# Attention probabilities turned by block transposes and transfers inside SBUF, modulation on ScalarE, a new order in a slot

**Trace summary.** The page is one execution under the profiler, slowest core; times in us unless marked ns, Lnnn a source line. Parts: engine busy times, 40 slices in busy tenths (PEclk is TensorE's granted clock), DMA queues, the critical chain, the costliest instruction groups (busy, mean ns, idle before and its releaser), DMA issues.

```text
span 575.6 us, 12359 instructions
## 1 busy us (share of the span) xinstructions
PE 545.6 (95%) x4515; PEld 425.9 (74%) x4515; DVE 408.3 (71%) x969; ACT 342.7 (60%) x1301; POOL 156.5 (27%) x149
## 2 busy tenths in 40 slices
PE   1999999989999999999999999999999999999677
PEld 1677776777778778777778777777777877787555
DVE  5755666668788777777778777777778665777593
ACT  1715676556666677665556567666556666677531
POOL 3131001123332223333333223323333111312245
PEclk9899999999999999999999999999999999999879
DMA  8641143012333333443333333343332212122313
GB/s 250 241 147 38 36 150 93 19 58 74 108 120 111 111 108 110 129 132 129 100 107 117 120 108 98 127 132 129 110 97 95 86 58 72 42 93 89 111 38 109
DMA packets 53603, 60.46 MB, mean 105 GB/s; under 512 B 5976, under 2 KB 30616, under 8 KB 53544
## 3 DMA queue, kind: packets, MB, share of 16 engines
q1 hardware_dynamic: 53272, 59.57, 31.6%
q0 software_dynamic: 160, 0.07, 0.0%
q10 hardware_dynamic: 112, 0.03, 0.0%
HBM read 38.63 MB, written 21.02 MB: 104 GB/s over the span
## 4 chain that ended last, share of the span: by engine, by line
PE 91%; DVE 4%; ACT 2%; DMA 1%; POOL 1%; issue 1%; ACTq 0%; DVEq 0%
PE bank_b L302 31%; PE bank_a L302 30%; PE bank_t L377 10%; PE score L360 6%; PE bank_y L388 6%; PE bank_y L395 3%; PE score L369 1%; DMA yT<-in_mask_BxS_ff_dram 1%; PE bank_t L339 1%; DVE probsT L815 1%; PE bank_a L449 1%; PE bank_t L302 1%; POOL zT_lo L717 1%; POOL res L713 1%; DVE y L843 1%
## 5 line engine op out<-in xcount | busy, mean ns | idle before, releaser
L579 ACT ACTIVATE probs<-score,neg_max 128x128 f32<-128x128 f32 x512 | 180.3, 381 | 0.0
L579 ACT ACTIVATION_READ_ACCUMULATOR probs<-score,neg_max 128x1 f32 x512 | 113.2, 221 | 0.0
L681 POOL TENSOR_TENSOR rstd<-var,minus_half 128x1 f32<-128x1 f32 (+1 forms) x37 | 27.6, 745 | 236.0 <-DVE var L775 184.7
L377 PE MATMUL bank_t<-ident,probs 128*128 128x128 f32 x512 | 79.2, 277 | 5.0 <-DVE probsT L815 4.3
L810 DVE TENSOR_REDUCE neg_max<-score 128x4 f32<-128x512 f32 x128 | 79.3, 680 | 2.8 <-PE score L369 2.6
L377 PEld LDWEIGHTS bank_t<-ident,probs 128*128 128x128 f32 x512 | 60.2, 140 | 28.2 <-issue 9.3
L686 POOL TENSOR_TENSOR v<-v,mask_tab 128x512 f32<-128x512 f32 x32 | 42.1, 1316 | 129.8 <-DVE v L804 129.8
L585 ACT ACTIVATE probsT<-bank_t 128x512 f32<-128x512 f32 x64 | 38.0, 594 | 63.5 <-PE bank_t L377 63.5
L597 ACT ACTIVATE hT_hi<-late 128x512 fp32r<-128x512 f32 x30 | 19.0, 633 | 88.0 <-DVE late L867 88.0
L815 DVE COPY probsT<-bank_t 128x512 f32<-128x512 f32 x64 | 44.2, 691 | 24.5 <-PE bank_t L377 24.5
L302 PE MATMUL bank_a<-zT_hi,wq_hi 128*128 128x512 f32 x128 | 54.1, 422 | 0.0
(11 more groups left out here) (163 smaller groups left out, 1079.5 us busy)
## 6 DMA issues: line engine op xcount, KB each, us to landing
late<-z_dram SPq DMA_DIRECT2D x152, 64.0 KB, 1.9
z<-in_x_dram SPq DMA_DIRECT2D x32, 256.0 KB, 2.8
res<-in_x_dram SPq DMA_DIRECT2D x32, 256.0 KB, 3.0
out_dram<-res SPq DMA_DIRECT2D x32, 256.0 KB, 2.0
z_dram<-late SPq DMA_DIRECT2D x28, 256.0 KB, 2.0
z_dram<-z_blocks SPq DMA_DIRECT2D x20, 256.0 KB, 2.0
late<-in_L_cond_emb_w_dram SPq DMA_DIRECT2D x2, 2048.0 KB, 8.0
z_turns<-z_dram SPq DMA_DIRECT2D x40, 64.0 KB, 1.9
```

Source lines behind the costliest of these rows:

```text
L377: last = nc.tensor.transpose(bank_t[:, cols], probs[h][:, cols], ident[:, :])
L579: last = act_fn(probs[h][:, cols], score[h][:, cols], ACT.Exp, bias=neg_max[:, s % 2, c:c + 1], accum_out=exp_sum[:, s % 2, c:c + 1])
L681: nc.gpsimd.tensor_tensor(rstd[:, cols], var[:, cols], minus_half[:, cols], ALU.pow).then_inc(rstd_done, count)
```

**Old kernel.**

- median of 3 runs: 575.45 us
- the profiled execution: its own time, its span: 577.51 us, 575.6 us
- TensorE busy: 545.6 us, 95%
- VectorE busy: 408.3 us, 71%
- ScalarE busy: 342.7 us, 60%
- DMA engines, from 200 to 300 us: share 0.36, 118 GB/s
- VectorE busy, from 200 to 300 us: 77.11 us
- ScalarE busy, from 200 to 300 us: 63.41 us
- four transfers of 64 KB z_turns<-z_dram, issue on the sync engine: 1.73 us (at 300.79 us)
- one STREAM_TRANSPOSE of 128x512, VectorE, mean: 712 ns

**Task.**

```
def layer_norm(x, w, b):
    m = jnp.mean(x, axis=-1, keepdims=True)
    v = jnp.var(x, axis=-1, keepdims=True)
    return (x - m) / jnp.sqrt(v + LN_EPS) * w + b
...
xn = layer_norm(x, norm_w, norm_b)
q = (xn @ q_w + q_b).reshape(Bx, Tx, H, -1)
k = (xn @ k_w + k_b).reshape(Bx, Tx, H, -1)
att = jnp.einsum('bnhl,bmhl->bnmh', q, k)
mask = src_mask.reshape(Bx, 1, Tx, 1)
att = att + (1.0 - mask) * -1000000.0
att = jax.nn.softmax(att, axis=2)
v = ((xn @ v_w + v_b) * src_mask[:, :, None]).reshape(Bx, Tx, H, -1)
y = jnp.einsum('bnmh,bmhl->bnhl', att, v).reshape(Bx, Tx, Dx)
e = jax.nn.silu(emb) @ emb_w + emb_b
scale, shift = jnp.split(e[:, None, :], 2, axis=2)
h = layer_norm(y, sb_norm_w, sb_norm_b) * (1.0 + scale) + shift
h = jax.nn.silu(h) @ out_w + out_b
return x + h
```

**Modification.** The exponentials of slots 0 to 30 are written back into the score banks. VectorE turns each bank by 32x32 blocks into one SBUF tile (four transposes a slot), and the sync engine moves the blocks to their places with 16 transfers of 64 KB from SBUF to SBUF, issued in one run. TensorE turns probabilities in the last slot only. The scores of the next slot wait for the block transposes in place of the exponentials. The modulation of a moved sequence goes from VectorE to ScalarE. The lists of all five engines are put in a new order; `turn_y` of slot s - 1 goes between two halves of the output projection, the copy `keep_y` on ScalarE comes after all the exponentials of the slot and `keep_k`.

```diff
-        probs = [sb(f"probs{h}", [P, GT]) for h in range(HPT)]
-        probsT = [sb(f"probsT{h}", [P, GT]) for h in range(HPT)]
+
+
+
+        p_blocks = sb("p_blocks", [P, HPT * GT])
+        p_turns = sb("p_turns", [P, HPT * GT])
+        probs = [p_blocks[:, h * GT:(h + 1) * GT] for h in range(HPT)]
+        last_probsT = [v[0][:, h, :] for h in range(HPT)]
...
+        QUADS = (0, 2, 1, 3)
...
+            def move_probs(s):
+                if s > 0:
+                    sp.wait_ge(av_done, s)
+                sp.wait_ge(probs_blocked, HPT * (s + 1))
+                for d in range(GB):
+                    for c in QUADS:
+                        a = (c + d) % GB
+                        sp.dma_start(p_turns[HD * c:HD * (c + 1), a * GT:(a + 1) * GT],
+                                     p_blocks[HD * a:HD * (a + 1), c * GT:(c + 1) * GT]).then_inc(p_moved, 16)
...
             for s in range(SEQS + 3):
+                if 0 <= s - 5 < SEQS - GB:
+                    put_z2(s - 5)
+                if ZD <= s + 6 < SEQS:
+                    put_z(s + 6)
...
+                if 0 <= s - 5 < SEQS - GB:
+                    move_z2(s - 5)
+                if ZD <= s + 6 < SEQS:
+                    move_z(s + 6)
+                if s < LAST:
+                    move_probs(s)
                 if s - 6 >= 0:
                     store(s - 6)
-                if 0 <= s - 4 < SEQS - GB:
-                    put_z2(s - 4)
-                if ZD <= s + 7 < SEQS:
-                    put_z(s + 7)
-                if 0 <= s - 4 < SEQS - GB:
-                    move_z2(s - 4)
-                if ZD <= s + 7 < SEQS:
-                    move_z(s + 7)
...
-                    pe.wait_ge(exp_done, HPT * s)
+                    pe.wait_ge(probs_blocked, HPT * s)
...
-            def turn_probs(s, h):
-                pe.wait_ge(exp_done, HPT * s + h + 1)
+            def turn_last_probs(h, bank):
+                pe.wait_ge(exp_done, HPT * LAST + h + 1)
                 for b in range(GB):
                     cols = slice(b * P, (b + 1) * P)
-                    last = nc.tensor.transpose(bank_t[:, cols], probs[h][:, cols], ident[:, :])
+                    last = nc.tensor.transpose(bank[:, cols], probs[h][:, cols], ident[:, :])
                 last.then_inc(probs_turned, 1)
 
             def weigh(s):
                 g, t = s // KT, s % KT
                 if t == 0:
                     pe.wait_ge(v_masked, GB * (g + 1))
-                pe.wait_ge(probsT_done, HPT * (s + 1))
+                if s < LAST:
+                    pe.wait_ge(p_moved, 256 * (s + 1))
+                else:
+                    pe.wait_ge(probsT_done, HPT)
+                turned = p_turns[:, :].rearrange("p (a h b n) -> p h b a n", a=GB, h=HPT, b=GB)
                 for b in range(GB):
                     cols = slice(b * P, (b + 1) * P)
                     for h in range(HPT):
-                        last = mm(bank_y[HD * h:HD * (h + 1), cols], v[g % 2][:, b, t * P + HD * h:t * P + HD * (h + 1)],
-                                  probsT[h][:, cols], start=True, stop=True, tile_position=(0, HD * h))
+                        moving = turned[:, h, b, :, :] if s < LAST else last_probsT[h][:, cols].rearrange("p (a n) -> p a n", a=GB)
+                        last = mm(bank_y[HD * h:HD * (h + 1), cols].rearrange("p (a n) -> p a n", a=GB),
+                                  v[g % 2][:, b, t * P + HD * h:t * P + HD * (h + 1)], moving, start=True, stop=True, tile_position=(0, HD * h))
                 last.then_inc(av_done, 1)
...
-                if within(s - 1):
-                    pe.wait_ge(probsT_done, HPT * s - 1)
-                    turn_probs(s - 1, 3)
+                if s + 5 < ZD:
+                    pe.wait_ge(zT_done, s + 5)
+                    turn_z(s + 5, bank_t)
                 if within(s + 1):
 
                     if s == 0:
                     if (s + 1) % KT == 0:
                         pe.wait_ge(zT_done, s + 5)
                     project("q", s + 1)
+                    pe.wait_ge(v_added, min(s + 4, SEQS))
+                    project("k", s + 1)
+                if s == LAST:
+                    pe.wait_ge(out_added, s - 6)
+                    project_out(s - 6, bank_a)
+                    turn_last_probs(0, bank_t)
+                    pe.wait_ge(k_kept, SEQS)
+                    turn_last_probs(1, bank_b)
+                    turn_last_probs(2, score[0])
                 if within(s - 1):
                     if s >= 2:
                         pe.wait_ge(y_done, s - 1)
                     weigh(s - 1)
-                if s + 5 < ZD:
-                    pe.wait_ge(probsT_done, HPT * s) if s > 0 else pe.wait_ge(zT_done, GB + 1)
-                    turn_z(s + 5, bank_t)
-                if within(s + 1):
-                    pe.wait_ge(v_added, min(s + 4, SEQS))
-                    project("k", s + 1, 0, 4)
-                if within(s - 1):
-                    turn_y(s - 1)
-                if within(s + 1):
-                    project("k", s + 1, 4, 4)
-                if within(s):
-                    if s + 5 < ZD:
-                        pe.wait_ge(zT_done, s + 6)
-                    else:
-                        pe.wait_ge(probsT_done, HPT * s)
-                    turn_probs(s, 0)
-                if within(s + 1):
-                    project("k", s + 1, 8, 4)
-                if within(s - 6):
+                if s == LAST:
+                    turn_last_probs(3, score[1])
+                if within(s - 6) and s != LAST:
                     if within(s + 1):
                         pe.wait_ge(q_kept, s + 2)
-                    elif s == SEQS - 1:
-                        pe.wait_ge(out_added, s - 6)
                     else:
                         pe.wait_ge(out_added, s - 6)
-                    project_out(s - 6, bank_a, 0, 4)
+                    project_out(s - 6, bank_a, 0, 6)
                 if s in (1, 3):
                     pe.wait_ge(q_kept, s + 2)
                     if s == 1:
                         pe.wait_ge(cond_done, 1)
                     embed_parts(s // 2)
-                if within(s):
-                    pe.wait_ge(probsT_done, HPT * s + 1)
-                    turn_probs(s, 1)
-                if within(s - 6):
-                    project_out(s - 6, bank_a, 4, 4)
-                if within(s - 6):
-                    project_out(s - 6, bank_a, 8, 4)
+                if within(s - 1):
+                    turn_y(s - 1)
+                if within(s - 6) and s != LAST:
+                    project_out(s - 6, bank_a, 6, 6)
                 if s in (1, 3):
                     embed_sum(s // 2)
-                if within(s):
-                    pe.wait_ge(probsT_done, HPT * s + 2)
-                    turn_probs(s, 2)
                 if within(s + 4):
...
+                if s == LAST and h == 0:
+                    sc.wait_ge(p_moved, 256 * LAST)
+                into = score[h] if s < LAST else probs[h]
                 for b in range(GB):
                     c = h * GB + b
                     cols = slice(b * P, (b + 1) * P)
-                    last = act_fn(probs[h][:, cols], score[h][:, cols], ACT.Exp, bias=neg_max[:, s % 2, c:c + 1],
+                    last = act_fn(into[:, cols], score[h][:, cols], ACT.Exp, bias=neg_max[:, s % 2, c:c + 1],
                                   accum_out=exp_sum[:, s % 2, c:c + 1])
                 last.then_inc(exp_done, 1)
 
-            def keep_probs(s, h):
-                sc.wait_ge(probs_turned, HPT * s + h + 1)
-                act_fn(probsT[h][:, :], bank_t[:, :], ACT.Copy).then_inc(probsT_done, 1)
+            def keep_last_probs(h, bank):
+                sc.wait_ge(probs_turned, h + 1)
+                act_fn(last_probsT[h], bank[:, :], ACT.Copy).then_inc(probsT_done, 1)
 
             def keep_y(s):
                 sc.wait_ge(av_done, s + 1)
                 act_fn(yT[:, :], bank_y[:, :], ACT.Copy).then_inc(yT_kept, 1)
+
+            def modulate_moved(n):
+                sc.wait_ge(z2_moved, 64 * (n + 1))
+                for k in range(KT):
+                    last = act_fn(u_half[part(n)][:, k * P:(k + 1) * P].rearrange("p (a n) -> p a n", a=GB), z2_turns[n % 2][:, :, k, :],
+                                  ACT.Identity, scale=mod_tab[:, k, n:n + 1], bias=mod_tab[:, KT + k, n:n + 1])
+                last.then_inc(u_done, 1)
...
             for s in range(SEQS + 1):
+                if s == 0:
+                    keep_z(GB, bank_t)
+                if ZD <= s + 5 < SEQS:
+                    keep_moved_z(s + 5)
                 if within(s - 6):
                     keep_h(s - 6)
-                if s == 0:
-                    keep_z(GB, bank_t)
-                if within(s - 1):
-                    keep_probs(s - 1, 3)
+                if s + 5 < ZD:
+                    keep_z(s + 5, bank_t)
                 if within(s):
                     exponentials(s, 0)
```

(74 more changed lines are left out.)

**Forecast.** It took a loop over three engines, 15.4 us a slot against 16.08, as the bound. Gains of 0.7 us in 19 to 22 full slots and up to 1 us in end slots sum to about 16 us: 560 us, range 544 to 579.

**After the run.** The kernel now needs 9.3% more time.

The kernel after took 629.71 us (median of 4 runs, 628.58 to 630.78), the one before 576.44 us on the same chip; the ratio is 1.0926, 95% interval 1.0888 to 1.0964. The change costs 53 us.

The account below looks back on a forecast made before the run.

Parts of the forecast that it names:

- What TensorE sheds: On TensorE, each slot loses four transposes, 1.75 us, so TensorE alone could repeat in 14.3 us instead of 16.08.
- The longer loop: In a full slot, from the maxima over exponentials, copies, y's turn and division back to the maxima: 15.4 us.
- The issues: Sync engine, each slot: 0.43 us per 64 KB issue, 6.9 us for 16, about 13 of 15.4 with the rest.
- The rival it named: Sync engine: SBUF-to-SBUF issues of 0.6 us or more make slots 16.5 or more, about 588 us; chance of slower 0.20.
- The ends: First seven slots, without output projection, gain next to nothing; the slots at the end gain up to 1 us each.
- The landing: In each slot, the moved probability blocks land some 4 us before the weighted sum asks for them.

**Why the prediction was wrong.**

The prediction said 560 us, between 544 and 579, and 0.71 for faster; the kernel took 629.7 us. The main cause of the measured time is the sync engine. It issues nearly all transfers of the kernel, one after the other; the change gives it 16 more a slot, and in the middle of the kernel it then needs 18.1 us a slot where TensorE needed 16.1 before. With the same bytes in 8 issues instead of 16 the kernel took 557.8 us; with all the work and the order kept, and four of the 16 issued by ScalarE, 567.8 us.

- **What TensorE sheds.** The prediction put four turns of the probabilities at 1.75 us a slot, so that TensorE alone could repeat in 14.3 us. With the sync engine relieved (the same bytes in 8 issues) three slots of four repeated in 14.75 us, and TensorE was busy for 14.56 of them. The term was nearly right, and over all slots the floor is not reached.
- **The longer loop.** It put the way from the maxima over the exponentials, the copies, the turn of y and back at 15.4 us a slot. With 8 issues the mean over slots 7 to 25 was 15.28 us: 14.75 in three of four, 16.40 in the one with the moments of y. The term was right. But it is not what bounds the kernel as changed. That this other kernel took 557.8 us, 2 us from the predicted 560, is in part luck: it gained 6.2 us from slot 1 to slot 7 and lost 6.2 us behind the maxima of slot 31, and the prediction had counted neither.
- **The issues, the step that failed.** The prediction took 0.43 us an issue from the fetches of z, whose source is DRAM, and put the sync engine at about 13 us of 15.4: 6.9 for the 16 issues and some 6.1 for the rest. The runs show 10.1 and 8.1, together 18.1 us. Three things were mis-sized. First, the pitch, the time from the start of one issue to the start of the next: 0.43 was the duration; from start to start these fetches take 0.47 us, and a transfer from SBUF to SBUF takes 0.63: 16 of them 10.1 us, not 6.9. With 32 KB or 128 KB each it stayed 0.63, and with the source in DRAM and the same shape it was 0.46, which brought the kernel to 563.2 us. Second, the wait of the sync engine between putting z2 (the normalised y) into DRAM and fetching it back: 2.4 us from the put's issue to the first fetch, which the fixed order of its instructions cannot use beyond two loads and another put. Third, one issue a slot stood 0.4 to 2 us longer than its like, whichever was due when a packet of 16 KB passed on the DMA queue called instruction (26 of 26 such packets between 95 and 560 us). The kernel before shows it too: at 298 us four fetches of z2 took 2.70 us to issue, where most of its slots have 1.74. The prediction read this as a cost that some transfers have, and its sum used the short one.
- **The rival it named.** "If an issue costs 0.6 us or more" was the condition that came true. It was given 588 us from 16.5 us a slot. With 0.6 us an issue the prediction's own terms give 15.7 (9.6 and 6.1), with the measured 0.63 they give 16.2; the second and third item above make the difference to 18.1. Its chance was too small: no transfer from SBUF to SBUF stood in the trace of before, so its cost was the least known number of the sum, multiplied by 16 and set against a slack of 2.4 us a slot (15.4 less 13).
- **The ends.** The first slots were said to gain next to nothing; from slot 1 to slot 7 they gained 5.8 us. The last part, from the maxima of slot 31, was not priced at all and became 11.0 us longer (44.7 to 55.7); with 8 issues a slot it was still 6.2 us longer. In that kernel TensorE's granted clock was 0.66 of full in the first 10 us of it (a mean of stretches at the two levels), where the kernel before had 1.00, and the last slot turns its probabilities after a whole output projection. Which of these costs the 6.2 us was not tried.
- **The landing.** The blocks were to land 4 us before the weighted sum asks for them. In the kernel as changed TensorE waited for them 27 times, 64.7 us in all; with 8 issues TensorE waited for none of them, VectorE once for 0.7 us and ScalarE once for 0.9. The early landing rested on the cheap issue, and fell with it.

**What to carry to other kernels.**

A queue that issues transfers is an engine with a busy time of its own, though the page does not count it as busy: add up its issues for a slot from start to start, with the waits of its list between them, and compare the sum with the slot before adding to it. Price an issue by one with the same kinds of source and destination: from SBUF to SBUF it was 0.63 us here, but a put from SBUF into DRAM had 0.44 to 0.51. Where none is in the trace, take the uncertainty times the count. When the sum is over, fewer and larger transfers help as much as issuing them elsewhere: here eight issues fewer gave 71.9 us and four on another queue 61.9 us, while halving the bytes gave nothing beyond 3 us. The Trainium skill, "DMA: Bandwidth & Descriptors", section "Rules for kernel authors", advises to join many small transfers into a large one; the run with 8 of 128 KB agrees.

**What the runs showed of the hardware.**

- An issue on the sync engine had a pitch (from start to start) of 0.63 us from SBUF to SBUF and 0.46 us from DRAM to SBUF, both for 32 rows of 2 KB, and about 0.63 us for rows of 1, 2 and 4 KB from SBUF to SBUF. ScalarE's queue took 2.48 us for four, the same cost, while the sync engine issued its own beside it.
- The long issues: in the kernel as changed all 26 packets of 16 KB on the DMA queue called instruction, between 95 and 560 us, coincide to about 1 us with an issue of the sync engine that took 0.4 to 2 us longer than its like. With the sync engine full this adds to every slot; in the kernel before most such packets fell into its idle time. The cause was not tested.
- The issue of the store of 256 KB (source in SBUF, destination DRAM) took 0.58 us right behind the 16 from SBUF, and 0.42 us behind the 16 from DRAM. In the kernel before, alone, it took 0.34 us. In these three places the cost of the same issue thus went with what stood ahead of it.
- The mean granted clock of TensorE fell from 0.988 to 0.940 with TensorE 82% busy instead of 95%. From 200 to 300 us it was 0.93 in the kernel as changed, a mean of stretches at the full and the half level (2.4 and 1.2 GHz), with TensorE busy for 86.5 us of the 100; with 8 issues a slot it was 1.00 there, with TensorE busy for 97.1. While the sync engine sets the pace this costs nothing that the runs show.
